# Router weights of layer 0: from a TensorE turn and a row store to a DMA of 4-byte elements

## The chip, the cores and the metric

The kernel runs on 1 core of one Trainium2 chip. The metric is the device time of one execution in microseconds, lower is better: 1027.35 us before, the median of 3 runs.

## What is computed

Sixteen sequences of 256 tokens with 128 features pass through two layers in float32. Each layer normalises its input and adds an attention branch and a mixture-of-experts branch to it. Of layer 0 the part around the change is this:

```
router_logits = flat @ router_w + router_b              # 8 experts
router_probs  = softmax(router_logits)
weights       = top-2 of router_probs at their experts, 0 elsewhere
shared_out    = gelu(flat @ sw1 + sb1) @ sw2 + sb2
expert_out    = gelu(flat @ rw1[e] + rb1[e]) @ rw2[e] + rb2[e]     # all 8 experts
out           = shared_out + sum over e of weights[:, e] * expert_out[e]
```

So one number per token and expert, 512 x 8 in one step of the kernel, has to meet the output of each expert.

## The kernel before

**Steps.** The work goes in 8 steps (`s` = 0 to 7) of two sequences, 512 tokens. Activations lie with features on the 128 partitions and the 512 tokens along the row (tile shape 128x512). One step is a stretch in three parts, and every engine runs its own list of the instructions in program order, with semaphores between the engines:

- `attention(s)`: eight units `u` of windowed attention for layer 0 (scores, exponentials, transposes, weighted values). Per unit TensorE (PE) does `turn(s, u, 0)` (L523, four transposes of exponentials), `weigh(s, u-1)` (L535), `turn(s, u, 1)` (L523) and `scores(s, u+2)` (L501, L510).
- `experts0(s)`: up and down products of layer 0's experts (L461 to L463, L598), between them the projections of the next step; `weigh0(s, e)` on VectorE (DVE, L1415) multiplies the output of expert `e` by its router weight. It reads that weight from `wb[:, e, :]`, where it must stand on all 128 partitions.
- `experts1(s)`: layer 1's experts for step s-1, and layer 1's attention for step s.

**Order.** The order on each engine is written out by hand in `pe_program`, `act_program`, `dve_program`, `pool_program` and `sp_program`. SyncE (SP) issues almost all DMAs and takes them strictly in order: a wait in it holds up all that stand behind it. In a step with s > 1 its order is `weights_layer0(s)`, `denominators(s)` (softmax denominators through memory to the tile `wide`, for `normalise` on GpSimd (POOL), L1788), the weights of layer 1, the next input and the output.

**Router weights of layer 0.** `route0_weights(s)` on DVE, in unit 1 of attention, leaves them in `wr0`, tokens on the partitions: partition p holds for tile t (of 4) and expert e the weight of token 128 t + p. To be spread over 128 partitions they go through memory (`scratch0`, 8 rows of 512 tokens). The way there:

1. PE, unit 3: `turn_weights0` (L572), four transposes of `wr0[:, t, :]` into a PSUM bank of the scores' ring, `score_bank(3, 1)`, 8 partitions x 512.
2. ScalarE (ACT), unit 4, between `exps(s, 4, 0)` and `exps(s, 4, 1)`: `wt0_copy` (L946) brings the bank to `wt0`, 8 partitions x 512.
3. SP, `weights_layer0` (L362): stores `wt0` to `scratch0`, 8 rows of 2 KB, and waits for it.
4. SP (L373): four loads of 512 KB, each of two experts' rows repeated over 128 partitions, into `wb`.

Steps 0 and 1 do the same with the turn in other units. `wt0` also carries the logits of the router before they are turned into rows (`logits0_copy`, `turn_logits0`).

Of the kernel before, what the change touches and what calls it, by code (L numbers as in the profile page):

```python
# [10 lines left out]
ALU = mybir.AluOpType  # L11
# [3 lines left out]
P = 128  # L15
# [3 lines left out]
TILES = TOK // P  # L19
# [67 lines left out]
def two_layers(nc, A, out):  # L87
    pe, act, dve, pool, sp = nc.tensor, nc.scalar, nc.vector, nc.gpsimd, nc.sync
    with ExitStack() as ctx:
# [68 lines left out]
        sm0 = sb("sm0", [P, TILES])  # L158
        top0 = sb("top0", [P, TILES, 8])
        mr0 = sb("mr0", [P, TILES, E0])  # L160
        wr0 = sb("wr0", [P, TILES, E0])
        wt0 = sb("wt0", [E0, TOK])

        qka = sb("qka", [P, 2, TOK])
# [62 lines left out]
        def bank(k):  # L227
            return ps[:, k, :]
# [115 lines left out]
        def sp_program():  # L344
            w = Waits(sp)
            sp.dma_start(xin[:, 0, :, :], A["x"][0]).then_inc(*X[0].one)
            for n, name in enumerate(load_order):
                if n % 2 == 0:
                    load(sp, name)
            sp.dma_start(xin[:, 1, :, :], A["x"][1]).then_inc(*X[1].one)  # L350

            def stage(n):
                if n >= 2:
                    w.wait_ge(*LOW.at(0, SPLIT_STAGED + n - 2))
                half, src, _ = staging(n)
                sp.dma_start(half, src).then_inc(STAGED[n % 2], 16)

            def weights_layer0(s):
                w.wait_ge(*WT0.at(s))
                for k in range(RING):  # L360
                    w.wait_ge(*(wb_layer0(k, 0) if s == 1 else wb_layer1(RING + k, s - 2)) if s else (WB[k], 0))
                sp.dma_start(scratch0, wt0[:, :]).then_inc(*SCRATCH0.one)  # L362
                w.wait_ge(*SCRATCH0.at(s))
                if s == 0:
                    w.wait_ge(*LOW.at(0, SPLIT_W1 + 2))
                for k in range(RING):
                    if s == 1:
                        w.wait_ge(*WEIGHTED0.at(0, 2 * k + 1))
                    elif s:
                        w.wait_ge(*HH_WEIGHED.at(s - 2, 1 + 2 * (RING + k) + 1))  # L370
                    src = bass.AP(tensor=scratch0.tensor, offset=2 * k * TOK,
                                  ap=[[0, P], [TOK, 2], [1, TOK]])
                    sp.dma_start(wb[:, 2 * k:2 * k + 2, :], src).then_inc(WB[k], 16)  # L373

            def weights_layer1(s, n):
                k = n % RING
                if n == 0:
                    w.wait_ge(*WT1.at(s))
                    sp.dma_start(scratch1, wt1[:, :]).then_inc(*SCRATCH1.one)
                w.wait_ge(*SCRATCH1.at(s))  # L380
                if n >= RING:
                    w.wait_ge(*HH_WEIGHED.at(s, 1 + 2 * (n - RING) + 1))
                elif s < LAST:
                    w.wait_ge(*WEIGHTED0.at(s + 1, 2 * k + 1))
                else:
                    w.wait_ge(*HH_WEIGHED.at(s - 1, 1 + 2 * (RING + k) + 1))
                for par in range(2):
                    src = bass.AP(tensor=scratch1.tensor, offset=(4 * n + par) * TOK,
                                  ap=[[0, 64], [2 * TOK, 2], [1, TOK]])
                    sp.dma_start(wb[64 * par:64 * par + 64, 2 * k:2 * k + 2, :], src).then_inc(WB[k], 16)  # L390

            def denominators(s):
                w.wait_ge(*DEN_COPIED.at(s))
                w.wait_ge(*DEN_WIDE.at(s - 1))
                sp.dma_start(scratch2, wden).then_inc(*SCRATCH2.one)
                w.wait_ge(*SCRATCH2.at(s))
                if s == 1:
                    w.wait_ge(*Z1_TURNED.at(0))
                else:
                    w.wait_ge(*GATED.at(s - 1))  # L400
                w.wait_ge(*HH_POOL.at(s - 2))
                w.wait_ge(*HH_DVE.at(s - 2))
                w.wait_ge(*OUT.at(s - 2))
                for par in range(2):
                    src = bass.AP(tensor=scratch2.tensor, offset=par * TOK,
                                  ap=[[0, 64], [2 * TOK, PAIRS], [1, TOK]])
                    sp.dma_start(wide[64 * par:64 * par + 64, :, :], src).then_inc(*DEN_WIDE.one)

            def output(s):
                w.wait_ge(*OUT_ROWS.at(s))  # L410
                sp.dma_start(out[s], orow[:, :, :]).then_inc(*OUT.one)

            for s in range(STEPS):
                if s == 0:
                    stage(0)
                    stage(1)
                    stage(2)
                    stage(3)
                    stage(4)
                if s == 1:  # L420
                    stage(7)
                    stage(8)
                weights_layer0(s)
                if s == 0:
                    stage(5)
                    stage(6)
                denominators(s)
                if s:
                    for n in range(RING):
                        weights_layer1(s - 1, n)  # L430
                if s + 2 < STEPS:
                    w.wait_ge(*X1.at(s))
                    sp.dma_start(xin[:, s % 2, :, :], A["x"][s + 2]).then_inc(*X[s % 2].one)
                if s:
                    for n in range(RING, 2 * RING):
                        weights_layer1(s - 1, n)
                    output(s - 1)
            for n in range(2 * RING):
                weights_layer1(LAST, n)
            output(LAST)  # L440
            sp.wait_ge(*OUT.at(LAST))


        def pe_program():
# [123 lines left out]
            def turn_weights0(s, k):  # L568
                w.wait_ge(*WEIGHTS0.at(s))
                take(k)  # L570
                for t in range(TILES):
                    m = pe.transpose(bank(k)[0:E0, t * P:(t + 1) * P], wr0[:, t, :], ident[:, :])  # L572
                m.then_inc(*WEIGHTS0_TURNED.one)
                freed[k] = WT0.at(s)

# [136 lines left out]
            def attention(s):  # L712
# [5 lines left out]
                for u in range(UNITS):  # L718
                    turn(s, u, 0)
                    if u == 0 and s > 1:  # L720
                        rows1(s - 2, 1)
                    if u:
                        weigh(s, u - 1)
                    turn(s, u, 1)
                    if 0 < u < UNITS - 2 or u == 0 and s < 2:
                        scores(s, u + 2)
                    if u == 0 and first:
                        turn_logits0(0, score_bank(0, 1))
                    if u == 0 and second:
                        rows0(0, score_bank(0, 1))  # L730
                    if u == 2 and second:
                        turn_weights0(s, score_bank(2, 1))
                    if u == 3 and s > 1:
                        turn_weights0(s, score_bank(3, 1))
                    if u == 5 and first:
                        turn_weights0(s, score_bank(5, 1))
                    if u == 4 and second:
                        turn_z1(0, score_bank(4, 1))
                    if u == 5 and second:
                        uv(0, 2, 0, 3)  # L740
                    if u == 6 and second:
                        uv(0, 0, 1, 4)
                        v1(0, 0, 5)
                    if u == 6 and not second:
                        up0_half(s, E0, 0)
                    if u == 7 and not second:
                        up0_half(s, E0, 1)
# [191 lines left out]
        def act_program():  # L939
# [164 lines left out]
            def attention(s):  # L1104
# [6 lines left out]
                for u in range(1, UNITS):  # L1111
# [6 lines left out]
                        exp0(s)  # L1118
                    if u == 3 and second:
                        wt0_copy(s, score_bank(2, 1))  # L1120
                    if u == 4 and s > 1:
                        wt0_copy(s, score_bank(3, 1))
                    if u == 6 and first:
                        wt0_copy(s, score_bank(5, 1))
                    if u == 5 and second:
# [140 lines left out]
        def dve_program():  # L1266
# [125 lines left out]

            def route0_weights(s):
                w.wait_ge(*EXP0.at(s))
                own(dve.tensor_reduce(sm0[:, :], pr0[:, :, :], AX_X, ALU.add))
                own(dve.reciprocal(mx0[:, :], sm0[:, :]))
                own(dve.tensor_tensor(pr0[:, :, :], pr0[:, :, :], spread(mx0[:, :], [(1, TILES), (0, E0)]),
                                      ALU.mult))
                dve.scalar_tensor_tensor(
                    out=wr0[:, :, :].rearrange("p t e -> p (t e)"), in0=mr0[:, :, :].rearrange("p t e -> p (t e)"), scalar=TAKEN,  # L1400
                    in1=pr0[:, :, :].rearrange("p t e -> p (t e)"), op0=ALU.is_equal,
                    op1=ALU.mult).then_inc(*WEIGHTS0.one)

            def weigh0(s, e):

# [638 lines left out]
```

## Time and profile before

| | us |
|---|---|
| median of 3 runs (lowest, highest) | 1027.35 (1027.15, 1031.48) |
| the profiled execution, its own time | 1027.42 |
| its span in the trace | 1026.1 |
| PE busy | 990.7 (97%) |
| DVE busy | 656.5 (64%) |
| ACT busy | 506.6 (49%) |
| POOL busy | 428.5 (42%) |

The span is the time from the first to the last instruction in the trace; the execution's own time lies 1.3 us above it. PE's busy time counts matmuls whose ends are modelled, so two that follow each other overlap a little in the rows; the time between the starts of the same instruction in two units is what a unit takes.

### The profile page before, as it was taken

The page shows a single profiled execution, that of the slowest core. Times are in us where ns is not written, and L with a number is a line of the kernel's source. Part 1 is how long each engine was busy: PE and PEld are TensorE (multiplying, and loading weights), DVE is VectorE, ACT ScalarE, POOL GpSimd, SP SyncE. Part 2 cuts the span into 40 slices and gives each one's busy share as a digit, 9 for nine tenths or more (in the row PEclk, how much of TensorE's full clock was granted, in tenths as well). Part 3 has the DMA queues.
Part 4 walks back from the last instruction along what each step waited for, and adds up shares of the span by engine and source line. Part 5 has one row for each costly group of instructions (what it writes and reads, how often), then busy time and mean ns, then how long its engine had stood idle before and what let it go on. Part 6 is the DMA issues. An engine that isn't in the chain of part 4 may idle for free.

```text
span 1026.1 us, 13382 instructions
## 1 busy us (share of the span) xinstructions
PE 990.7 (97%) x4440; PEld 619.8 (60%) x4440; DVE 656.5 (64%) x1553; ACT 506.6 (49%) x1193; POOL 428.5 (42%) x339
## 2 busy tenths in 40 slices
PE   5999999999999999999999999999999999999998
PEld 2655555675656756566555666556665566656655
DVE  4956758586664876658766577656776466724933
ACT  3654663625645266452664536545464544645222
POOL 4865337550084402753036520465206541044333
PEclk9999999999999999999999999999999999999999
DMA  7150310610423004220232302232023220243061
GB/s 269 33 144 1 115 42 1 136 42 11 125 65 92 22 25 114 72 82 21 70 89 73 82 1 94 66 92 63 7 88 86 65 60 11 85 105 82 22 154 33
DMA packets 34564, 72.78 MB, mean 71 GB/s; under 512 B 4544, under 2 KB 5312, under 8 KB 34112
## 3 DMA queue, kind: packets, MB, share of 16 engines
q1 hardware_dynamic: 33072, 69.03, 24.5%
q10 hardware_dynamic: 1424, 2.90, 0.8%
q8 instruction: 35, 0.57, 0.2%
q14 instruction: 33, 0.27, 0.1%
HBM read 69.04 MB, written 2.88 MB: 70 GB/s over the span
## 4 chain that ended last, share of the span: by engine, by line
PE 90%; DVE 5%; issue 2%; ACT 2%; DMA 0%; POOL 0%; DVEq 0%; ACTq 0%; POOLq 0%
PE ps L598 12%; PE ps L701 12%; PE ps L461 9%; PE ps L463 9%; PE ps L462 9%; PE ps L510 6%; PE ps L523 5%; PE ps L535 5%; PE ps L676 3%; PE ps L606 3%; PE ps L485 3%; PE ps L492 2%; PE ps L647 2%; PE ps L456 1%; PE ps L655 1%
## 5 line engine op out<-in xcount | busy, mean ns | idle before, releaser
L1102 ACT ACTIVATE wide<-ps 128x512 f32<-128x512 f32 x136 | 81.1, 596 | 220.2 <-PE ps L463 219.7
L1031 ACT ACTIVATE pw<-ps,w_cols 128x512 f32<-128x512 f32 x144 | 98.6, 687 | 110.0 <-PE ps L463 108.5
L1798 POOL TENSOR_TENSOR atc<-atc,wide 128x512 f32<-128x512 f32 x64 | 82.0, 1283 | 148.2 <-DVE atc L1544 148.2
L991 ACT ACTIVATE pw<-ps,nmax 128x256 f32<-128x256 f32 x256 | 118.1, 471 | 47.5 <-DVE nmax L1338 47.4
L598 PE MATMUL ps<-pw,w_w 128*128 128x512 f32 x288 | 136.1, 595 | 0.0
L1780 POOL TENSOR_TENSOR kr<-qks,w_rope 128x512 f32<-128x512 f32 x32 | 43.5, 1361 | 193.4 <-DVE qks L1316 193.4
L1349 DVE COPY pt<-ps 128x512 f32<-128x512 f32 x128 | 85.5, 681 | 29.6 <-PE ps L523 28.6
L1338 DVE TENSOR_REDUCE nmax<-ps 128x4 f32<-128x1024 f32 (+1 forms) x80 | 79.2, 1007 | 31.9 <-PE ps L510 31.9
L1415 DVE SCALAR_TENSOR_TENSOR pt<-ps,w_cols,wb 128x512 f32<-128x512 f32 x64 | 47.7, 746 | 77.6 <-PE ps L598 52.2
L461 PE MATMUL ps<-yc,eg 128*128 128x512 f32 x128 | 96.6, 755 | 0.0
L523 PE MATMUL ps<-ident,pw 128*128 128x128 f32 x512 | 82.3, 283 | 13.3 <-DVE pt L1349 8.4
L598 PEld LDWEIGHTS ps<-pw,w_w 128*128 128x128 f32 x288 | 54.2, 191 | 56.5 <-issue 54.4
L1792 POOL TENSOR_TENSOR pt<-pt 128x512 f32<-128x512 f32 x48 | 64.1, 1335 | 57.3 <-DVE pt L1415 57.3
L523 PEld LDWEIGHTS ps<-ident,pw 128*128 128x128 f32 x512 | 54.9, 141 | 52.3 <-issue 31.1
L1798 POOL TENSOR_TENSOR pt<-pt,wide 128x512 f32<-128x512 f32 x48 | 61.6, 1284 | 55.6 <-DVE pt L1544 54.5
L461 PE MATMUL ps<-yc,w 128*128 128x512 f32 x144 | 81.6, 566 | 2.4 <-ACT pw L1031 2.4
L1544 DVE TENSOR_TENSOR pt<-ps,wb 128x512 f32<-128x512 f32 x64 | 44.1, 688 | 56.9 <-PE ps L463 55.2
L510 PE MATMUL ps<-kr,qr 64*128 64x256 f32 x512 | 72.6, 402 | 0.8 <-DVE qr L1329 0.8
L535 PE MATMUL ps<-pt,vr 128*64 128x256 f32 x512 | 69.4, 392 | 0.0
L1544 DVE TENSOR_TENSOR atc<-ps,wb 128x512 f32<-128x512 f32 x64 | 43.8, 686 | 37.4 <-PE ps L463 30.5
L701 PE MATMUL ps<-atc,w_ed 128*128 128x512 f32 x128 | 66.6, 602 | 0.4 <-POOL atc L1798 0.4
L701 PE MATMUL ps<-pt,w_ed 128*128 128x512 f32 x128 | 65.9, 599 | 0.0
(204 smaller groups left out, 2063.7 us busy)
## 6 DMA issues: line engine op xcount, KB each, us to landing
wb<-scratch SPq DMA_DIRECT2D x128, 256.0 KB, 4.0
wb<-scratch SPq DMA_DIRECT2D x32, 512.0 KB, 5.3
wide<-scratch SPq DMA_DIRECT2D x16, 512.0 KB, 5.9
xin<-in_x SPq DMA_DIRECT2D x8, 256.0 KB, 2.8
out<-wide SPq DMA_DIRECT2D x8, 256.0 KB, 2.1
w_w<-in_w ACTq DMA_DIRECT2D x1, 1152.0 KB, 11.3
wb<-in_w SPq DMA_DIRECT2D x1, 1152.0 KB, 11.9
w_ed<-in_ed SPq DMA_DIRECT2D x1, 1024.0 KB, 16.9
```

The lines of the kernel that those rows point to most:

```text
L461: pe.matmul(bank(k), high, moving[:, 0, :], start=True, stop=False)
L462: pe.matmul(bank(k), high, moving[:, 1, :], start=False, stop=False)
L463: return pe.matmul(bank(k), low, moving[:, 0, :], start=False, stop=True)
L510: m = pe.matmul(ps[:, b, qt * SEQ:(qt + 1) * SEQ], qr[rows, p, q0:q0 + P], kr[rows, p, g * SEQ:(g + 1) * SEQ], start=False, stop=True, ski ...
L523: m = pe.transpose(bank(k)[:, j * P:(j + 1) * P], pw[:, u % 2, 2 * par + qt, kt * P:(kt + 1) * P], ident[:, :])
L535: m = pe.matmul(bank(b)[64 * par:64 * par + 64, 0:SEQ], vr[:, 2 * g + kt, 2 * p + par, :], pt[:, u % 2, 4 * par + 2 * kt:4 * par + 2 * kt ...
L598: pe.matmul(bank(k), w2[:, e, c, :], hid[:, n % 4, :], start=c == 0, stop=c == 1 and e < E0).then_inc(*DOWN0.one)
L701: pe.matmul(bank(ACC), sd[:, :] if c < 0 else ed[:, c, :], hh[(c + 1) % len(hh)], start=c < 0, stop=c == CH1 - 1).then_inc(*DOWN.one)
L991: m = act.activation(pw[:, u % 2, j, :], ps[:, score_bank(u, par), qt * SEQ:(qt + 1) * SEQ], ACT.Exp, bias=nmax[:, u % 3, j:j + 1], scale= ...
L1031: act.activation(hid[:, n % 4, :], bank(UPS0[n % 2]), ACT.Gelu, bias=cols[:, C_B1 + 2 * e + c:C_B1 + 2 * e + c + 1], scale=1.0).then_inc(* ...
L1544: dve.tensor_tensor(hh[h], bank(k), wb[:, c % (2 * RING), :], ALU.mult).then_inc(*HH_WEIGHED.one)
L1798: pool.tensor_tensor(hh[h], hh[h], sgl[:, (c + 1) % 3, :], ALU.mult).then_inc(*HH_POOL.one)
```

## The change

From step 2 on, step 1 and 2 of the way above are dropped: PE's four transposes and ACT's copy. DVE writes `wr0` with experts outside and tiles inside (in all steps), and SP stores it straight to `scratch0`: element (p, e, t) goes to row e, column 128 t + p. Partitions become neighbours in memory, so each element of 4 bytes is a run of its own: 128 x 32 = 4096 of them. SP waits for `WEIGHTS0` (DVE's result) where it waited for `WT0` (ACT's copy). DVE waits, before it writes `wr0`, for the store of the step before. The four loads are as before.

```diff
-        wr0 = sb("wr0", [P, TILES, E0])
+        wr0 = sb("wr0", [P, E0, TILES])
...
             def weights_layer0(s):
-                w.wait_ge(*WT0.at(s))
+                if s > 1:
+                    w.wait_ge(*WEIGHTS0.at(s))
+                else:
+                    w.wait_ge(*WT0.at(s))
                 for k in range(RING):
                     w.wait_ge(*(wb_layer0(k, 0) if s == 1 else wb_layer1(RING + k, s - 2)) if s else (WB[k], 0))
-                sp.dma_start(scratch0, wt0[:, :]).then_inc(*SCRATCH0.one)
+                if s > 1:
+                    by_token = bass.AP(tensor=scratch0.tensor, offset=0, ap=[[1, P], [P, E0 * TILES]])
+                    with nc.allow_non_contiguous_dma(reason="a weight of 4 bytes goes to each row"):
+                        sp.dma_start(by_token, wr0[:, :, :].rearrange("p e t -> p (e t)")).then_inc(*SCRATCH0.one)
+                else:
+                    sp.dma_start(scratch0, wt0[:, :]).then_inc(*SCRATCH0.one)
                 w.wait_ge(*SCRATCH0.at(s))
...
-                    m = pe.transpose(bank(k)[0:E0, t * P:(t + 1) * P], wr0[:, t, :], ident[:, :])
+                    m = pe.transpose(bank(k)[0:E0, t * P:(t + 1) * P], wr0[:, :, t], ident[:, :])
...
-                    if u == 3 and s > 1:
-                        turn_weights0(s, score_bank(3, 1))
...
-                    if u == 4 and s > 1:
-                        wt0_copy(s, score_bank(3, 1))
...
             def route0_weights(s):
                 w.wait_ge(*EXP0.at(s))
+                w.wait_ge(*SCRATCH0.at(s - 1))
...
                 dve.scalar_tensor_tensor(
-                    out=wr0[:, :, :].rearrange("p t e -> p (t e)"), in0=mr0[:, :, :].rearrange("p t e -> p (t e)"), scalar=TAKEN,
-                    in1=pr0[:, :, :].rearrange("p t e -> p (t e)"), op0=ALU.is_equal,
-                    op1=ALU.mult).then_inc(*WEIGHTS0.one)
+                    out=wr0[:, :, :].rearrange("p e t -> p t e"), in0=mr0[:, :, :], scalar=TAKEN, in1=pr0[:, :, :],
+                    op0=ALU.is_equal, op1=ALU.mult).then_inc(*WEIGHTS0.one)
```

## Rows read from the trace of the kernel before

**Rows 1.** The page: span, busy time, and the chain that ended last.

```profile
span 1026.1 us, 13382 instructions
PE 990.7 (97%) x4440; PEld 619.8 (60%) x4440; DVE 656.5 (64%) x1553; ACT 506.6 (49%) x1193; POOL 428.5 (42%) x339
...
PE 90%; DVE 5%; issue 2%; ACT 2%; DMA 0%; POOL 0%; DVEq 0%; ACTq 0%; POOLq 0%
```

**Rows 2.** Busy us (x instructions) of PE, PEld, DVE, ACT, POOL; PE clock, DMA share, GB/s.

```profile
253.30:378.00 124.70, 123.23 (x556) 77.30 (x557) 82.66 (x196) 63.41 (x151) 49.46 (x37) 1.00 0.24 65
...
751.80:876.50 124.70, 123.23 (x558) 77.31 (x556) 80.06 (x185) 63.41 (x150) 47.90 (x36) 1.00 0.23 63
```

**Rows 3.** Timeline of PE, units 2 to 5 of attention, step 4.

```profile
499.03 0.66 PE L523 MATMUL ps<-ident,pw 128*128 128x128 f32 x4
...
502.50 0.66 PE L523 MATMUL ps<-ident,pw 128*128 128x128 f32 x4
...
504.37 0.60 PE L572 MATMUL ps<-ident,wr 128*8 128x128 f32 x4
504.81 0.60 PE L523 MATMUL ps<-ident,pw 128*128 128x128 f32 x4
...
506.54 0.66 PE L523 MATMUL ps<-ident,pw 128*128 128x128 f32 x4
...
510.01 0.66 PE L523 MATMUL ps<-ident,pw 128*128 128x128 f32 x4
```

**Rows 4.** Timeline of ACT, the same units.

```profile
505.01 0.59 ACT L946 ACTIVATE wt<-ps 8x512 f32<-8x512 f32 x1 [1.44 <-PE ps L572]
505.50 0.45 ACT L991 ACTIVATE pw<-ps,nmax 128x256 f32<-128x256 f32 x1
```

**Rows 5.** Timeline of DVE, step 4: weights ready, and around their first uses.

```profile
499.40 0.19 DVE L1399 SCALAR_TENSOR_TENSOR wr<-mr,pr 128x32 f32<-128x32 f32 x1
...
526.10 0.75 DVE L1415 SCALAR_TENSOR_TENSOR pt<-ps,w_cols,wb 128x512 f32<-128x512 f32 x1 [3.60 <-PE ps L598]
528.36 0.01 DVE L1316 LOAD_MASK_SELECT qks<-ps  x1 [1.51 <-PE ps L485]
```

**Rows 6.** Timeline of SP's queue, step 4 (start, time of issue, line).

```profile
505.62 0.29 SPq L362 DMA_DIRECT2D scratch<-wt  x1
507.50 1.75 SPq L373 DMA_DIRECT2D wb<-scratch  x4
520.74 0.29 SPq L395 DMA_DIRECT2D scratch<-pt  x1
522.21 1.24 SPq L407 DMA_DIRECT2D wide<-scratch  x2
```

**Rows 7.** Landing of the first of the four loads, issued at 507.50.

```profile
L373 SPq DMA_DIRECT2D wb<-scratch x1: 319/319/319, 507.5 to 507.5; - x1
DMA to landing us min/median/max: 4.0/4.0/4.0
```

**Rows 8.** DMA of 15 to 16 us, while the weights are loaded.

```profile
DMA packets 411, 0.34 MB, mean 340 GB/s; under 512 B 137, under 2 KB 326, under 8 KB 410
...
q10 hardware_dynamic: 201, 0.22, 62.2%
q1 hardware_dynamic: 210, 0.12, 47.1%
```

**Rows 9.** DMA of 380.9 to 382.4 us: the store L362 alone.

```profile
DMA packets 16, 0.02 MB, mean 11 GB/s; under 512 B 8, under 2 KB 8, under 8 KB 16
...
q1 hardware_dynamic: 16, 0.02, 5.8%
```

**Rows 10.** POOL's first `normalise` of step 4, landing of `wide`, PE's wait.

```profile
536.52 1.26 POOL L1788 TENSOR_TENSOR atc<-atc,wide 128x512 f32<-128x512 f32 x1
...
DMA to landing us min/median/max: 5.1/6.0/6.9
...
PEld ps L606: 0.2, 1
```

## The prediction

> **What bounds the kernel now.** I read the page first. PE is busy for 97% of the span and carries 90% of the chain that ended last [rows 1]; no other engine comes near. Then the busy time by stretch: in step 2 and again in step 6 PE works 123.2 of 124.7 us [rows 2]. The reader is to see two things there: a step is bound by PE nearly from end to end, and the steps repeat to within the reading, so step 4, which I read closely, may stand for all six steps that the change touches. The clock granted to PE is 1.00 in both stretches, so there is no clock to win or lose. Two consequences: what the change takes out of PE's list, or out of a wait of PE, comes back once per step; and anything the change makes late is free until PE has to wait for it.
>
> The timeline of PE shows what the turn costs. The second turn of a unit starts at 499.03 in one unit and at 502.50 in the next, 3.47 us apart; the next starts at 506.54, which is 4.04 us later, and the one after at 510.01, again 3.47 [rows 3]. Only the long unit holds the four transposes of L572.
>
> **What is removed.** PE: the transposes start at 504.37 and the next work of PE at 504.81, so they hold PE for 0.44 us [rows 3]. The unit is longer by 4.04 - 3.47 = 0.57 us, so 0.13 us more is in it. I put it down to ACT: its copy of the bank starts only at 505.01, and the exponentials that the turn at 506.54 needs start behind it at 505.50, 0.49 us later [rows 4]. Without the copy they start as in the other units. Both parts go, so the gain is 0.57 us a step and 6 x 0.57 = 3.4 us in all. If the 0.13 stayed, it would be 6 x 0.44 = 2.6 us. I take 3.4, as the neighbouring units on both sides show what this unit is without it. The ACT copy itself (0.59 us) lies in an engine that is busy for half of the step, and gives nothing beyond that.
>
> **What is added to DVE.** The last instruction of the routing, 0.19 us [rows 5], now writes with a stride. Should it double, 0.19 us more lies in an attention in which DVE has gaps (82.7 of 124.7 us busy, [rows 2]): nothing. If those gaps were gone it would cost 6 x 0.19 = 1.1 us. The added wait for the store of the step before is met more than 100 us earlier. Steps 0 and 1 keep their transposes with a stride in the columns they load; eight small loads, no term.
>
> **What is moved: the store and all behind it in SP's queue.** SP now waits for the DVE result. It is ready at 499.40 + 0.19 = 499.6 [rows 5], where the old store was issued at 505.62 and let SP go on at 507.50, 1.9 us later [rows 6]. So the new store starts 6.0 us earlier. Then it may take much longer. Call T the time from its issue until SP goes on.
>
> *When does T begin to cost?* The first of the four loads lands 4.0 us after its issue [rows 7], and its first reader is the multiplication of expert 0 at 526.10 [rows 5], at 525.5 once the 0.57 is gained. So T may be 525.5 - 4.0 - 499.6 = 21.9 us with nothing late at all. Behind that multiplication DVE stands idle for 1.5 us before its next work at 528.36 [rows 5], so lateness up to 1.5 us is also swallowed: T = 23.4 us. Past this the rotation of the next step's keys on DVE, POOL behind it, and the bank into which PE puts expert 2 are late, and PE stalls. I charge every microsecond past 23.4 in full, in six steps.
>
> *What stands behind it in the queue?* The loads take 1.75 us to issue, then come the denominators, issued at 520.74 [rows 6], 520.2 after the gain. They are held up only when T > 520.2 - 1.75 - 499.6 = 18.8 us. And they have slack of their own: `wide` lands 6.9 us at the latest after an issue at about 522.8, at 529.7, and its first reader on POOL starts at 536.52 [rows 6, 10], 6.8 us later. So they cost nothing below T = 25.6 us. They matter, since PE's product with `wo0` (L606) waits 0.2 us for POOL already [rows 10], so that chain has no slack of its own behind the first `normalise`. The layer-1 weights, the input and the output come later still in that queue.
>
> *How long is T?* The trace has no store of 4-byte elements, so I bound its price. There are 4096 elements, 256 per DMA engine when 16 share them. Below: the completions are packets of a few bytes too, and if an element cost next to nothing T would be the 1.9 us of the old store. Above: the old store alone shows 16 packets, 8 of them rows of 2 KB, at 5.8% of 16 engines over 1.5 us, which is 1.39 us of engine time [rows 9]; charged to the 8 rows alone that is 174 ns a row. At 174 ns T is 1.9 + 256 x 0.174 = 46.4 us. The nearest row lies between: from 15 to 16 us, while small tables are loaded, the engines are full, and 411 packets go in 1 us, 137 of them under 512 B and 326 under 2 KB. Their shares are 62.2 + 47.1 = 109.3% of 16 us, which is 17.5 us, or 43 ns a packet [rows 8]. I take 43 ns, as an element of 4 bytes is hardly dearer than that mixture, most of which are short rows: T = 1.9 + 256 x 0.043 = 12.9 us. That direction (from memory) is not the store's, which is why the upper end stays far off.
>
> So with T = 12.9 the store ends at 512.5, the loads are issued by 514.2, six microseconds ahead of the denominators, and the first weights land at 516.5, nine ahead of their reader. The point at which the change begins to lose is (23.4 - 1.9) / 256 = 84 ns an element, twice the price I take.
>
> The rows show that short packets are not free of a price per packet: 43 ns for some hundreds of bytes, where 174 ns carry 2 KB. The Trainium skill, "DMA: Bandwidth & Descriptors", section Specifications, adds that a transfer below 512 B is a read-modify-write. No run here shows this for a store; it would speak against the change, and its own time is the second rival.
>
> **Sum.** Removed 3.4 us, added 0. Span 1026.1 - 3.4 = 1022.7 us, the profiled execution's own time 1027.42 - 3.4 = 1024.0, which stands 0.07 us above the median of the runs; from the median, 1027.35 - 3.4 = 1023.9 us, 0.33% less.
>
> **The rivals.**
>
> 1. *Slower: elements at the price of rows.* Each element is a write to memory of its own, with neighbours in memory written by different engines, and costs like one of the 2 KB rows. For it: the rows' price is the only one of a store in this trace. Against it: short packets went at a quarter of it on the way in [rows 8, 9]. At 174 ns T = 46.4 us, 23.0 past the point, and the time is 1023.9 + 6 x 23.0 = 1162 us. It decides from 84 ns an element on. A milder form takes 19 times the old 1.9 us, T = 36 us, 12.7 past the point: 1023.9 + 76 = 1100 us. The factor is the one in the Trainium skill, "DMA: Bandwidth & Descriptors", section Rules for kernel authors, which warns against turning data by a plain DMA with a rearranged access pattern (a 19x difference); the old store is no DMA transpose, so the number is an estimate on that page's factor. Chance of both forms: 0.18.
> 2. *The price doubles.* If a small write takes a read and a write, 2 x 43 = 86 ns, T = 23.9 us: 0.5 us past the point, 1023.9 + 6 x 0.5 = 1027 us, and 1031 at most if part of DVE's idle 1.5 us isn't there. The denominators would go out 5 us late and still not matter. Chance 0.08.
> 3. *The gain is swallowed.* Another engine holds the end of the step, and the 0.57 us turns into a wait. For it: POOL is close behind PE at L606. Against it: that chain starts from PE's own products and moves with them, and PE has 1.5 us idle in 124.7 [rows 2]. Time 1027.35, chance 0.06.
>
> **Numbers.** My forecast, hidden store and 3.4 us gained, has a chance of 0.68 and its own range is 1022.5 (a little more than the unit's difference, with the scatter of runs) to 1025.5. A measurement of this kernel tells 0.5% from no change, so the bounds are 1022.2 and 1032.5 us. Faster by over 0.5% needs a gain 1.5 times the whole difference of the unit: 0.03, out of the first case. Slower by over 0.5% is rival 1 and the tail of rival 2: 0.19. The rest, 0.78, is within 0.5%. The range is 1022.5 to 1033 us: it leaves out rival 1 but for its beginning, up to 90 ns an element (T = 24.9, 1.5 us past the point).
>
> **What the profile after would show.** No L572 and no L946 copy to `wt` in steps 2 to 7; every unit of attention 3.47 us; the step 124.1 us instead of 124.65. The store issued at DVE's result, six microseconds earlier in the unit; some 24,600 more packets under 512 B; SP going on about 13 us later. No wait of DVE at L1415 for a DMA. The forecast is wrong if SP waits over 22 us for the store; then L1415 is released by the DMA and PE waits for DVE at the start of the experts. It is wrong in a smaller way if the long unit only shrinks by 0.44, or if another product waits longer than before.

## The result, and the profile after

The changed kernel takes 1023.76 us (median of 20 runs, 1022.07 to 1028.16) against 1027.34 (20 runs, 1025.48 to 1031.49): the ratio is 0.9961, 95% interval 0.9951 to 0.9971. That is 3.6 us less; 1023.9 was forecast. The profiled execution took 1022.37 us.

The page of the changed kernel, to be laid beside [rows 1], with its packets and the queue that SP feeds:

```profile
span 1021.1 us, 13335 instructions
PE 987.3 (97%) x4416; PEld 617.2 (60%) x4416; DVE 657.4 (64%) x1553; ACT 503.9 (49%) x1187; POOL 428.3 (42%) x339
...
DMA packets 59140, 72.78 MB, mean 71 GB/s; under 512 B 29168, under 2 KB 29936, under 8 KB 58688
...
q1 hardware_dynamic: 57648, 69.03, 25.8%
```

24 transposes and 6 copies are gone, and 24,576 packets (6 x 4096) have come. The two steps of [rows 2] again, 0.6 and 0.7 us shorter at the same fullness:

```profile
746.40:870.50 124.10, 122.74 (x553) 76.96 (x552) 80.07 (x185) 62.93 (x148) 47.86 (x36) 1.00 0.25 63
253.30:377.30 124.00, 122.63 (x553) 76.93 (x551) 82.64 (x195) 62.87 (x150) 49.41 (x37) 1.00 0.27 65
```

The second turns of units 1 to 4 on PE in step 4, where [rows 3] had one step of 4.04 us; now each is 3.47:

```profile
496.14 0.66 PE L531 MATMUL ps<-ident,pw 128*128 128x128 f32 x4
...
499.61 0.66 PE L531 MATMUL ps<-ident,pw 128*128 128x128 f32 x4
...
503.08 0.66 PE L531 MATMUL ps<-ident,pw 128*128 128x128 f32 x4
...
506.55 0.66 PE L531 MATMUL ps<-ident,pw 128*128 128x128 f32 x4
```

DVE around the weights (against [rows 5]), then SP's queue (against [rows 6]), the landing of the first load (against [rows 7]) and SP's waits for the stores (total, times, longest):

```profile
496.51 0.22 DVE L1404 SCALAR_TENSOR_TENSOR wr<-mr,pr 128x32 f32<-128x32 f32 x1
522.63 0.75 DVE L1419 SCALAR_TENSOR_TENSOR pt<-ps,w_cols,wb 128x512 f32<-128x512 f32 x1 [3.59 <-PE ps L606]
```

```profile
496.76 0.38 SPq L368 DMA_DIRECT2D scratch<-wr  x1
512.14 1.74 SPq L381 DMA_DIRECT2D wb<-scratch  x4
517.27 0.29 SPq L403 DMA_DIRECT2D scratch<-pt  x1
522.00 1.24 SPq L415 DMA_DIRECT2D wide<-scratch  x2
```

```profile
DMA to landing us min/median/max: 5.4/5.4/5.4
```

```profile
SPq L381 <- DMA scratch<-wr: 93.4, 6, 16.4
...
SPq L415 <- DMA scratch<-pt: 29.1, 8, 4.7
```

The store goes out at DVE's result, and SP goes on after 93.4 / 6 + 0.38 = 15.9 us on the mean of six. DVE's first use of a weight is still released by PE, as before. But the way of the denominators has become longer: `wide` is loaded 4.7 us after the store of the denominators, where it was 1.5 [rows 6].

The spans differ by 5.0 us (1026.1, 1021.1), the medians by 3.6, the fastest runs by 3.4 (1025.48, 1022.07). Most of the rest, 1.2 us, lies ahead of the change, in step 1, where the profiled execution of before had a stretch at a lower granted clock (0.62). First the kernel before, then the changed one, the same work of PE:

```profile
136.80:141.30 4.50, 4.45 (x11) 2.81 (x11) 0.41 (x2) 3.08 (x5) 0.00 (x0) 0.62 1.01 221
```

```profile
136.70:140.00 3.30, 3.27 (x11) 2.04 (x12) 0.17 (x2) 2.81 (x5) 0.00 (x0) 1.00 1.02 235
```

So a change of 3 us is read from the length of a step and from medians, not from two spans.

### The profile page after: what moved, and what is told of

It is laid out like the page before. It is cut to its first block, busy times and chain, and to the rows that moved or that the text cites. A ratio compares the mean times of both kernels' runs of the same rounds, so it can differ in the third digit from the quotient of the medians.

```text
span 1021.1 us, 13335 instructions
## 1 busy us (share of the span) xinstructions
PE 987.3 (97%) x4416; PEld 617.2 (60%) x4416; DVE 657.4 (64%) x1553; ACT 503.9 (49%) x1187; POOL 428.3 (42%) x339
## 4 chain that ended last, share of the span: by engine, by line
PE 91%; DVE 4%; issue 2%; ACT 1%; DMA 0%; POOL 0%; ACTq 0%; DVEq 0%; POOLq 0%
PE ps L606 12%; PE ps L709 12%; PE ps L469 9%; PE ps L471 9%; PE ps L470 9%; PE ps L518 6%; PE ps L531 6%; PE ps L543 6%; PE ps L493 3%; PE ps L500 3%; PE ps L684 3%; PE ps L614 3%; PE ps L655 2%; PE ps L464 1%; PE ps L673 1%
## 5 line engine op out<-in xcount | busy, mean ns | idle before, releaser
L1419 DVE SCALAR_TENSOR_TENSOR pt<-ps,w_cols,wb 128x512 f32<-128x512 f32 x64 | 47.8, 746 | 77.0 <-PE ps L606 49.2
L531 PE MATMUL ps<-ident,pw 128*128 128x128 f32 x512 | 82.6, 284 | 12.5 <-DVE pt L1353 8.4
## 6 DMA issues: line engine op xcount, KB each, us to landing
w_ed<-in_ed SPq DMA_DIRECT2D x1, 1024.0 KB, 17.6
```

The lines of the kernel that those rows point to most:

```text
L531: m = pe.transpose(bank(k)[:, j * P:(j + 1) * P], pw[:, u % 2, 2 * par + qt, kt * P:(kt + 1) * P], ident[:, :])
```

## Experiments

All are edits of the changed kernel. "Wait" is the time from the issue of the (first) element store until SP goes on, the mean of six steps: SP's waits for it by the trace, and the time of issue.

**1. The removed work put back, the new store kept.**

```diff
+                    if u == 3 and s > 1:
+                        turn_weights0(s, score_bank(3, 1))
...
+                    if u == 4 and s > 1:
+                        wt0_copy(s, score_bank(3, 1))
```

> The element store as in the changed kernel, and the four transposes (PE) and the copy (ACT) kept beside it in steps 2 to 7, their result unused. Theory (the gain is PE's turn and copy alone, the store is hidden): the time goes back to that of the kernel before, 1027.3 us within 1 us, and the long unit of attention is 4.04 us again. Rival (part of the gain comes from the earlier or slower store, or from other waits it displaced): clearly under 1026 us or over 1029 us.

1027.18 us, ratio to before 0.9998 (0.9989 to 1.0007). The long unit is 4.04 us again. The whole gain is the turn and the copy; moving the store earlier and making it longer gives and costs nothing that can be measured.

**2. The turn put back, the copy not.**

```diff
+                    if u == 3 and s > 1:
+                        turn_weights0(s, score_bank(3, 1))
...
-                freed[k] = WT0.at(s)
+                freed[k] = WT0.at(s) if s < 2 else WEIGHTS0_TURNED.at(s)
```

> The element store, the four transposes kept in steps 2 to 7, the copy on ACT left out. Theory (0.44 us of the unit is PE's own work, 0.13 us is PE waiting for exponentials behind the copy): unit of 3.91 us, time 1023.8 + 6 x 0.44 = 1026.4 us. Rival (the transposes alone make the unit long, the copy nothing): unit of 4.04 us, 1027.3 us.

1025.47 us, 0.9983 (0.9974 to 0.9991). PE of this kernel, two second turns with the transposes between them:

```profile
501.20 0.66 PE L531 MATMUL ps<-ident,pw 128*128 128x128 f32 x4
503.06 0.60 PE L580 MATMUL ps<-ident,wr 128*8 128x128 f32 x4
...
505.05 0.66 PE L531 MATMUL ps<-ident,pw 128*128 128x128 f32 x4
```

The unit is 3.85 us: the transposes are worth 0.38 us and the copy, which holds no PE time, 0.19. Both parts are there, so the theory stands, with a split of 0.38 and 0.19 in place of 0.44 and 0.13. The median is 0.9 us under the 1026.4 that was expected: 1.7 us above the changed kernel, where six times 0.38 would be 2.3.

That the copy works through the exponentials can be seen. In the kernel before, the exponentials of unit 4 start 2.31 us after ACT's `atc` copy ahead of them (at 505.50, [rows 4]), since `wt0_copy` first waits 1.44 us for the transposes; without the copy they start 0.27 us after it. First before, then this kernel:

```profile
503.19 0.38 ACT L946 ACTIVATE atc<-ps 128x256 f32<-128x256 f32 x1
```

```profile
501.88 0.38 ACT L954 ACTIVATE atc<-ps 128x256 f32<-128x256 f32 x1
502.15 0.48 ACT L999 ACTIVATE pw<-ps,nmax 128x256 f32<-128x256 f32 x1
```

And PE's weight load for the second turn waits for them in the kernel before (total, times, longest; 500 to 508 us) and in experiment 1, and not here:

```profile
PEld ps L523 <- ACT pw L991: 0.6, 1, 0.6
```

**3. The row store in place of the element store.**

```diff
-                        sp.dma_start(by_token, wr0[:, :, :].rearrange("p e t -> p (e t)")).then_inc(*SCRATCH0.one)
+                    sp.dma_start(scratch0, wt0[:, :]).then_inc(*SCRATCH0.one)
```

> Turn and copy left out as in the changed kernel, but the store is the old one of 8 rows of 2 KB from the old tile, issued at the same moment as the element store (the router weights of layer 0 do not reach memory from step 2 on; that part of the computation is left out). Theory (the element store is hidden in full): the same time as the changed kernel, 1023.8 us within 1 us, with the wait of SP down from 15 to 17 us to 1.9 us. Rival (the element store costs something by crowding): faster than the changed kernel by over 1 us.

1023.69 us, 0.9962 (0.9948 to 0.9977), the time of the changed kernel. SP waits 1.4 us. The element store, eleven times as long, costs nothing that can be measured.

**4 to 7. What the length of the wait costs.** A second store behind the first, waited for; its size and layout set the wait.

```diff
+                    w.wait_ge(*SCRATCH0.at(s))
+                    again = bass.AP(tensor=scratch3.tensor, offset=0, ap=[[1, P], [P, n]])
...
+                        sp.dma_start(again, wr0[:, :, :].rearrange("p e t -> p (e t)")[:, 0:n]).then_inc(*EXTRA.one)
+                    w.wait_ge(*EXTRA.at(s - 2))
```

Here n = 16 and 32. In the two runs that came later the destination is `ap=[[512, P], [16, n]]`, elements 64 bytes apart, with n = 8 and 32.

> Behind the element store of steps 2 to 7 a second one of half the elements (2048) into a tensor of its own, and SP waits for it too. Theory (a price per element, about 53 ns on each of 16 engines, on a fixed 1.9 us): the second store takes 8.7 us, SP goes on 24 to 26 us after the first issue, 1 to 2 us past the point of 23.4 us: 1024 + 6 x (1 to 2) = 1030 to 1036 us. Rival (most of the 15 us is a fixed drain): the second takes over 11 us, the time is over 1045 us.

> The element store twice, one after the other, in steps 2 to 7; SP waits for both. Theory (every microsecond past 23.4 us is charged in full): SP goes on 31 to 34 us after the issue, 8 to 10 us late, 1024 + 6 x (8 to 10) = 1072 to 1084 us. Rival (the denominators held up in the queue of SP are the nearer bound): more than 1090 us. Rival (PE has other work to put in between): under 1065 us.

> Behind the element store of steps 2 to 7 a second, short one of 1024 elements 64 bytes apart into a tensor of its own, waited for, so that SP goes on 20 to 21 us after the first issue. Theory (the point of 23.4 us, slack behind the denominators of 6.8 us): no cost, 1023.8 us within 1 us. Rival (the straight line through the two dearer runs, 12.9 us a step at 31 to 32 us of wait and 18.5 at 37 us, meets zero at 18.5 us, which is where the denominators begin to be held up): 1024 + 6 x 2 = 1036 us.

> The same with all 4096 elements 64 bytes apart in the second store, so that SP goes on 25 to 26 us after the first issue. Theory (point of 23.4 us, each microsecond past it in full): 1024 + 6 x 2 = 1036 us. Rival (point of 18.5 us): 1024 + 6 x 7 = 1066 us.

| kernel | wait, us | time, us | above 1023.76, per step | wait less that | granted clock, mean | PE busy above 987.3, per step |
|---|---|---|---|---|---|---|
| changed kernel | 15.9 | 1023.76 | 0 | | 0.999 | 0 |
| 1024 more, apart | 21.7 | 1034.8 | 1.8 | 19.9 | 0.997 | 0.6 |
| 4096 more, apart | 26.0 | 1066.26 | 7.1 | 18.9 | 0.985 | 2.6 |
| 2048 more | 31.4 | 1101.27 | 12.9 | 18.5 | 0.978 | 4.4 |
| 4096 more | 37.1 | 1134.86 | 18.5 | 18.6 | 0.959 | 4.4 |

The ratios to before are 1.007 (1.005 to 1.0089), 1.0378 (1.0358 to 1.0398), 1.0699 (1.0665 to 1.0732) and 1.1024 (1.0978 to 1.107). From one row to the next a microsecond more costs 1.0 to 1.2 us a step, which is the slope that was charged. The point was not right: nothing is lost at 15.9 us and 1.8 us a step at 21.7, so it lies between them and not at 23.4, at about 20 us if a slope of one holds down to it. The rival took both later runs.

The slope is not waiting alone. The last column is the same work of PE done more slowly, by the profiled executions (0.2 of it, in the first two long waits at least, is the stretch of step 1 shown above): after a long stand the granted clock is at half. In the kernel with 4096 more PE busy is this, and two stretches of 4 us in its step 4, the first with PE idle, show a clock of 0.50, the lower of the two levels (1.2 GHz):

```profile
PE 1013.9 (89%) x4416; PEld 625.7 (55%) x4416; DVE 660.0 (58%) x1553; ACT 504.1 (44%) x1187; POOL 426.0 (38%) x339
```

```profile
570.00:574.00 4.00, 0.00 (x0) 0.00 (x0) 0.00 (x0) 0.00 (x0) 0.00 (x0) 0.50 0.61 155
574.00:578.00 4.00, 2.53 (x3) 1.18 (x4) 2.57 (x5) 0.00 (x0) 1.86 (x2) 0.50 1.00 362
```

So the 18.5 that the two longest waits give when carried back in a straight line is not a point at which anything is seen to happen.

I had expected 24 to 26 us of wait for the half-size store and it was 31.4: the second store took 12.4 us where I had 8.7, and the first one 19, longer than in the changed kernel. Why the first is longer in those two kernels stays open.

What decides is seen in the kernel with 1024 more elements. SP's queue, then POOL, DVE and PE in the same step:

```profile
499.24 0.38 SPq L370 DMA_DIRECT2D scratch<-wr  x1
515.88 0.37 SPq L374 DMA_DIRECT2D scratch<-wr  x1
520.37 1.76 SPq L388 DMA_DIRECT2D wb<-scratch  x4
522.22 0.39 SPq L410 DMA_DIRECT2D scratch<-pt  x1
529.93 1.24 SPq L422 DMA_DIRECT2D wide<-scratch  x2
```

```profile
537.75 1.64 POOL L1799 TENSOR_TENSOR atc<-atc,wide 128x512 f32<-128x512 f32 x1 [2.19 <-DMA wide<-scratch]
```

```profile
525.11 0.75 DVE L1426 SCALAR_TENSOR_TENSOR pt<-ps,w_cols,wb 128x512 f32<-128x512 f32 x1 [3.60 <-PE ps L613]
...
530.02 0.75 DVE L1426 SCALAR_TENSOR_TENSOR pt<-ps,w_cols,wb 128x512 f32<-128x512 f32 x1 [0.76 <-DMA scratch<-pt]
...
540.71 0.75 DVE L1426 SCALAR_TENSOR_TENSOR pt<-ps,w_cols,wb 128x512 f32<-128x512 f32 x1 [1.86 <-POOL pt L1803]
```

```profile
549.69 2.01 PE L507 MATMUL ps<-w_wv,zc 128*128 128x512 f32 x2 [2.04 <-DVE qr L1340]
```

The weights are not late: their first use, at 525.11, is released by PE. But the store of the denominators, 16 KB, goes out right behind 2 MB of weight loads and comes back after 7.7 us instead of 1.5. DVE's second multiplication waits for it (it may write over the tile with the denominators only when they are in memory), `wide` is loaded 7 us later, POOL waits 2.19 us for it, and through POOL and DVE PE stands 2.04 us. The step before it in the same kernel tells the denominators from the weights: SP goes on after 21.1 us there too, but the denominators come back after 6.5 us, and neither DVE nor POOL waits for them. That step, from one element store to the next, is 124.8 us, 0.7 longer than in the changed kernel (124.08); the one shown above is 127.9, 3.8 longer. Step 3, and the element store of step 5:

```profile
374.43 0.38 SPq L370 DMA_DIRECT2D scratch<-wr  x1
...
395.57 1.76 SPq L388 DMA_DIRECT2D wb<-scratch  x4
397.42 0.36 SPq L410 DMA_DIRECT2D scratch<-pt  x1
403.88 1.24 SPq L422 DMA_DIRECT2D wide<-scratch  x2
...
627.15 0.38 SPq L370 DMA_DIRECT2D scratch<-wr  x1
```

With longer waits the weights are late as well: in the kernel with 4096 more apart DVE waits 7.85 us for them.

**8 to 11. What an element costs.** The same tile, or half of it, stored in other pieces, in a tensor of its own; one execution of each kernel. A "run" is a piece that is contiguous in memory.

```diff
-                    by_token = bass.AP(tensor=scratch0.tensor, offset=0, ap=[[1, P], [P, E0 * TILES]])
+                    by_token = bass.AP(tensor=scratch3.tensor, offset=0, ap=[[512, P], [16, E0 * TILES]])
```

That is the one with elements 64 bytes apart; the others have `[[1, P], [P, 16]]` with half of the tile, `[[32, P], [1, 32]]` and `[[2, P], [2 * P, 16], [1, 2]]`.

> The element store with half the elements (2048), into a tensor of its own (the weights of layer 0 do not reach their rows from step 2 on; that part is left out). Theory (price per element): the wait of SP for it is 1.9 + 128 x 0.053 = 8.7 us. Rival (a fixed drain behind the last element): over 11 us.

> The same 4096 elements, but each goes to a place of its own 64 bytes from the next, in a tensor of its own (the weights of layer 0 do not reach their rows; that part is left out). Theory (each element has its price, wherever it goes): 15 to 17 us of wait as in the changed kernel. Rival (the price is that of 32 neighbours in one piece of memory written by different engines, one after the other): under 8 us.

> The same 16 KB from the same tile, not turned: 128 rows of 128 bytes, one from each partition (the weights of layer 0 do not reach their rows; that part is left out). Theory (a price per run, not per byte): 8 runs an engine, the wait of SP is 2 to 2.5 us. Rival (reading 128 partitions is what is slow): over 6 us.

> The same 16 KB in 2048 runs of 8 bytes (pairs of tiles side by side in memory, in a tensor of its own; the weights of layer 0 do not reach their rows; that part is left out). Theory (a price per run): half of the wait above the fixed part, 1.9 + 128 x 0.053 = 8.7 us. Rival (a price per byte): 15 us or more.

| store | runs | wait, us | time of one execution, us |
|---|---|---|---|
| changed kernel | 4096 of 4 B, neighbours | 15.9 | |
| half of the elements | 2048 of 4 B, neighbours | 12.5 | 1027.69 |
| 64 bytes apart | 4096 of 4 B | 9.5 | 1024.03 |
| pairs | 2048 of 8 B, neighbours | 8.1 | 1023.99 |
| not turned | 128 of 128 B | 1.4 | 1024.0 |

No single theory takes all four. Reading 128 partitions is cheap (1.4 us). Apart from each other the elements have a price of their own: (9.5 - 1.4) / 256 = 32 ns, if they are spread evenly over 16 DMA engines. By that price half of them would take 1.4 + 128 x 0.032 = 5.5 us. Beyond it the three stores with neighbours take 15.9 - 9.5 = 6.4, 12.5 - 5.5 = 7.0 and 8.1 - 5.5 = 2.6 us. So in these four the surcharge for neighbours does not fall with the number of elements, but it falls when twice as many bytes go in one run and half as many writes meet in one piece of memory. That this is one write waiting for the other in the memory is my reading of four numbers; the runs don't show the memory.

The run with half the elements is 3.7 us slower than the other three, although its wait is shorter than the changed kernel's. DVE stands in each step, here behind a PE instruction which was done at 508.74:

```profile
508.08 0.66 PE L532 MATMUL ps<-ident,pw 128*128 128x128 f32 x4
```

```profile
509.62 0.69 DVE L1354 COPY pt<-ps 128x512 f32<-128x512 f32 x1 [1.13 <-PE ps L532]
```

In the other units DVE waits 0.29 us at this place. What comes late just then is a packet of instructions, discussed below. It is one execution, so this stays an observation.

**12. The element store in step 1 too.**

```diff
-                if s > 1:
+                if s:
                     w.wait_ge(*WEIGHTS0.at(s))
```

and the turn and copy of step 1 are taken out.

> The element store from step 1 on, so that the turn and copy go in step 1 too. Theory: there the weights are ready some 30 us ahead of their first reader, so the store is hidden as well and the gain is one unit more, 0.4 to 0.6 us: 1023.3 us. Rival (the store collides with the loads of step 1 or holds the denominators up): 1024 us or more.

1024.05 us, 0.9974 (0.9965 to 0.9983): no better than the changed kernel, whose interval is 0.9951 to 0.9971. From the routing result to the last copy of the units DVE takes 20.43 us with the edit and 20.42 without: PE is not what a unit of step 1 waits for, and its turn was free. The rival's reason isn't there either: the store is hidden in step 1.

## Why the prediction was right, and which steps were not

- **The gain: right.** 6 x 0.57 = 3.4 us were forecast, 3.6 came. Experiment 1 shows that it is the turn and the copy, experiment 2 that both count. Their sizes were off (0.38 and 0.19 for 0.44 and 0.13): a unit's length is a good measure of what it holds, the distance of two starts inside it less so. The exponentials were held up by 2.0 us, not by the 0.49 of the copy alone, because the copy itself waits for the transposes; of this 0.19 us reached PE.
- **The strided write of DVE: right.** 0.19 us became 0.22, and the units around it kept their 3.47 us.
- **The length of the store: too short.** The term "256 x 0.043" was wrong in size and in form: T was 15.9 us, not 12.9, which is (15.9 - 1.9) / 256 = 55 ns an element if spread evenly. By experiments 8 to 11 it is made of 1.4 us, 32 ns an element and 6.4 us for neighbours. The row it came from was of reads, and none of their rows shared a piece of memory.
- **The point at which T costs: wrong.** The step that failed is "what stands behind it in the queue": "they cost nothing below T = 25.6 us". I shifted the denominators by the time that SP holds them, and left their own duration as it was. Behind 2 MB of loads their 16 KB take 4.7 us (changed kernel, step 4) to 7.7 instead of 1.5, and I had not seen that DVE's second multiplication waits for them. The landing of the first load, 4.0 us in my sum, was 5.4 too. The measured point lies between 15.9 and 21.7 us, at about 20 by a slope of one, which is (19.9 - 1.9) / 256 = 70 ns an element and not 84.
- **So the cover was thin.** By my sum 23.4 - 12.9 = 10.5 us lay between T and the point; it was about 19.9 - 15.9 = 4. The longest of the six waits, 16.4 + 0.4 us, leaves 3. That the store stayed hidden was in part luck: both errors together still fit under the real slack.
- **Rival 1** did not come, but was nearer than its prices: 1.3 times the measured price (70 against 55 ns) decides, not twice. Its mild form is borne out in direction: turned, the 16 KB take 15.9 us, as rows 1.4, a factor of 11, and this length was hidden. The Trainium skill ("DMA: Bandwidth & Descriptors", Rules for kernel authors) sets a plain DMA with a rearranged access pattern against the hardware DMA transpose, with a 19x difference; no run here has that transpose, so its factor was not measured.
- **Rival 2** doubled the price and put T at 23.9 us, for 1027 us. By the runs (1.8 us a step at 21.7 us, 7.1 at 26.0) that T would cost about 4.5 us a step, 1051 us, far outside my range: the range was too narrow on its upper side for the very case it meant to include.
- **Rival 3** did not come: POOL and DVE moved with PE.

## What to carry to other kernels

This kernel is bound by one engine, and moving a small turn into a DMA eleven times as slow paid that engine's time and the wait that the turn had caused it, because the DMA ended before the next thing in its queue was due. Measure that cover to the next DMA in the queue with its own duration under the new traffic: the small store behind the large loads, 1.5 us before, took 4.7 to 7.7. A run that lengthens the wait on purpose tells the distance to the edge, which the time of the changed kernel doesn't; look at the granted clock in it too, as a bound engine that stands long costs more than the stand.

## What the runs showed of the hardware that was not expected

- 4-byte stores to memory: 9.5 us for 4096 elements 64 bytes apart (32 ns an element, spread evenly over 16 engines), and 6 to 7 us more for the whole store when partitions are neighbours in memory. The packets of the element store in the changed kernel are recorded within the first 11 us; SP goes on at 15.4 us, with no packet recorded between.
- A packet of instructions is fetched more slowly beside such a store. One of 16 KB takes 12.3% of 16 engines over 0.5 us, 1.0 us, in step 4 of the kernel before; 49.2%, 3.9 us, in step 4 of the changed one, and 44.7%, 3.6 us, in its step 6. Step 4 before, then after:

```profile
q8 instruction: 1, 0.02, 12.3%
```

```profile
q8 instruction: 1, 0.02, 49.2%
```

The next one, on queue 14, comes 14.5 us into the step with untouched rows of 128 B, 16.0 in the changed kernel and 17.0 with half the elements, where DVE stood still from 16.1 to 17.2, the first 0.3 us of it for PE. That the two belong together is likely by their times and was not tested.
- A wait of PE of 2.4 us for ACT in step 1 was followed by 4.5 us at a mean granted clock of 0.62, between the two levels, in the profiled execution of the kernel before, and by 3.3 us at 1.00, the upper level (2.4 GHz), for the same work in that of the changed one: 1.2 us in this stretch. The work of PE up to there is the same in both, and the wait is 2.36 us in both; why the clock fell in one stays open.
